# Layer norms, score matmuls, head and tail of a two-layer causal attention and feed-forward kernel

## The edit

- POOL computes a negated mean and normalises with the pair (add, multiply) where it had (subtract, multiply). It takes the inverse deviation and the tiles of the second norm at steps 3 and 4 of slot 1, ahead of a mask, where it had them at step 6 behind one; those of the first norm stand at steps 6 and 10 of slot 0, behind the mask of step 9. The masks themselves move by a step or so.
- The transpose of the first norm (`xn_t`) goes from step 3 to step 6 of slot 1, behind `max_t`; `vproj`, `attn_t` and `fr` move by one or two steps. DVE's and ACT's steps follow.
- The maxima's rows go to the end of each 64-row half of `aug`, with rows of zeros (against ones) between, so `pass1` multiplies 61 rows where it had 48 and `pass2` 64 where it had 51.
- Head: the first sequence is loaded by tile, DVE normalises unit 0 and does two splitting subtractions of it, some memsets come later, an exponential of one column runs first on ACT, and the terms of Q are sent without waiting for those of K.
- Tail: DVE normalises the last unit and does its last addition in two halves, each stored when done.

```diff
-AUG_ROWS = TERM_ROWS + PARTS
 HALF = 64
+MAX_ROW = HALF - PARTS
...
-    [(3, "vproj", 0, 0), (4, "max_t", -1, 3), (6, "attn_t", -2, 0), (10, "oproj", -2, 0)],
-    [(3, "xn_t", 2, 0), (4, "max_t", 0, 0), (9, "fx_t", -2, 0), (11, "fk", -2, 0)],
-    [(3, "fr", -2, 0), (4, "max_t", 0, 1), (8, "fv", -2, 0), (11, "qproj", 2, 0)],
+    [(2, "vproj", 0, 0), (4, "max_t", -1, 3), (8, "attn_t", -2, 0), (10, "oproj", -2, 0)],
+    [(4, "max_t", 0, 0), (6, "xn_t", 2, 0), (9, "fx_t", -2, 0), (11, "fk", -2, 0)],
+    [(1, "fr", -2, 0), (4, "max_t", 0, 1), (8, "fv", -2, 0), (11, "qproj", 2, 0)],
     [(2, "onat", -1, 0), (4, "max_t", 0, 2), (7, "onat", -1, 1), (10, "kproj", 2, 0)],
...
-            load_x(0, x_in[0])
+            for t in range(TILES):
+                sp.dma_start(x_sb[:, t * DM:(t + 1) * DM], xr[0][:, t, :]).then_inc(x_tile[t], 16)
...
-                sp.wait_ge(part0, due(sp, (v + 1) * 2))
-                sp.wait_ge(part1, due(sp, (v + 1) * 2))
-                sp.wait_ge(part2, due(sp, (v + 1) * 2))
...
-                for side, t0, n, part, step in TERM_RUNS:
+                for at, (side, t0, n, part, step) in enumerate(TERM_RUNS):
+                    if at % PARTS == 0:
+                        sp.wait_ge(part0, v * 2 + side + 1)
+                        sp.wait_ge(part1, v * 2 + side + 1)
+                        sp.wait_ge(part2, v * 2 + side + 1)
...
-                    row = HALF * par + TERM_ROWS
+                    row = HALF * par + MAX_ROW
...
-            for b in range(BATCH):
+            for b in range(BATCH - 1):
...
-            sp.wait_ge(out_done, 16 * BATCH)
+            b = BATCH - 1
+            for n in range(2):
+                sp.wait_ge(x_half, n + 1)
+                at = b * SEQ + n * (SEQ // 2)
+                sp.dma_start(orr[b][:, 2 * n:2 * n + 2, :],
+                             x_sb[:, at:at + SEQ // 2].rearrange("p (t d) -> p t d", d=DM)).then_inc(out_done, 16)
+            sp.wait_ge(out_done, 16 * (BATCH + 1))
...
-                    last = pe.matmul(out[:, n_, :], aug[row:row + TERM_ROWS, 0, pair, qt * P:(qt + 1) * P],
-                                     aug[row:row + TERM_ROWS, 1, pair, 0:length], start=True, stop=True)
+                    last = pe.matmul(out[:, n_, :], aug[row:row + MAX_ROW, 0, pair, qt * P:(qt + 1) * P],
+                                     aug[row:row + MAX_ROW, 1, pair, 0:length], start=True, stop=True)
...
-                                     aug[row:row + AUG_ROWS, 1, pair, kt * P:(kt + 1) * P],
-                                     aug[row:row + AUG_ROWS, 0, pair, kt * P:SEQ], start=True, stop=True)
+                                     aug[row:row + HALF, 1, pair, kt * P:(kt + 1) * P],
+                                     aug[row:row + HALF, 0, pair, kt * P:SEQ], start=True, stop=True)
...
+            act.wait_ge(warm_set, 1)
+            act.activation(warm[:, 1:2], warm[:, 0:1], ACT.Exp)
             act.wait_ge(setup, SETUP)
...
                     for i in range(STEPS):
                         exps(*pass2_group(u, s), i)
                         if s == 0:
-                            if i == 3:
+                            if i == 2:
                                 take(u, "vproj", 0)
                             if i == 4:
                                 take(u - 1, "max_t", 3)
-                            if i == 6:
+                            if i == 7:
                                 take(u - 2, "attn_t", 0)
                             if i == 10:
                                 out_copy(u - 1, 1)
                         if s == 1:
-                            if i == 1:
+                            if i == 2:
                                 cast_part(u + 1, 0, 0)
-                                cast_part(u + 1, 0, 1)
-                            if i == 2:
-                                take(u + 2, "xn_t", 0)
                             if i == 4:
                                 take(u, "max_t", 0)
+                                cast_part(u + 1, 0, 1)
+                            if i == 6:
+                                take(u + 2, "xn_t", 0)
                             if i == 8:
                                 take(u - 2, "fx_t", 0)
                                 cast_part(u + 1, 1, 0)
-                            if i == 10:
+                            if i == 11:
                                 cast_part(u + 1, 1, 1)
                         if s == 2:
                             if i == 0:
                                 take(u - 2, "fk", 0)
-                            if i == 2:
+                            if i == 1:
                                 take(u - 2, "fr", 0)
                             if i == 4:
                                 take(u, "max_t", 1)
...
+            dve.memset(zero_t[:, :], 0.0).then_inc(setup, 1)
+            dve.memset(warm[:, 0:1], 0.0).then_inc(warm_set, 1)
             dve.memset(fx[:, 0:1], 0.0).then_inc(setup, 1)
             dve.memset(eps_t[:, :], EPS).then_inc(setup, 1)
             dve.memset(mhalf[:, :], -0.5).then_inc(setup, 1)
 
-            for par in range(2):
-
-                ones = slice(HALF * par + HALF // 2, HALF * (par + 1))
-                dve.memset(aug[ones, 1, :, :].rearrange("p a n -> p (a n)").bitcast(F32), TWO_MINUS_ONES).then_inc(setup, 1)
-            dve.wait_ge(x_in[0], 16)
...
+                if v == 0 and which == 0:
+                    for par in range(2):
+
+                        ones = slice(HALF * par + HALF // 2, HALF * (par + 1))
+                        dve.memset(aug[ones, 1, :, :].rearrange("p a n -> p (a n)").bitcast(F32), TWO_MINUS_ONES).then_inc(operands_set, 1)
 
             def first_stats(v, t):
...
+            def normalise(v, which, x, t):
+
+                if not active(v) or (v, which) not in ((0, 0), (UNITS - 1, 1)):
+                    return
+                if t == 0:
+                    dve.wait_ge(ln_rstd[which], v + 1)
+                    dve.wait_ge(made["fx_t" if which else "xn_t"], v)
+                tile = slice(t * P, (t + 1) * P)
+                dve.tensor_scalar(xn[which][:, tile], x[:, tile], mv[which][:, t, 0:1], rstd[which][:, t:t + 1],
+                                  ALU.subtract, ALU.mult).then_inc(ln_done[which], 1)
+
+            def first_normalise(v, t):
+
+                if active(v):
+                    normalise(v, 0, x_at(v), t)
+
+            def first_rest(v, k, side):
+
+                if v != 0:
+                    return
+                half = slice(side * SEQ, (side + 1) * SEQ)
+                dve.wait_ge((part0, part1)[k], due(dve, v * 2 + (side + 1)))
+                if k == 0:
+                    dve.tensor_tensor(qk_rest[:, half], qk_rot[:, half], parts[:, 0, side, :], ALU.subtract).then_inc(rest0, 1)
+                else:
+                    dve.tensor_tensor(parts[:, 2, side, :], qk_rest[:, half], parts[:, 1, side, :],
+                                       ALU.subtract).then_inc(part2, 1)
+
...
+                if v == UNITS - 1:
+                    dve.wait_ge(taken["fv"], UNITS)
+                    for n in range(2):
+                        half = slice(n * (SEQ // 2), (n + 1) * (SEQ // 2))
+                        dve.tensor_tensor(x_at(v + BATCH)[:, half], gated[:, half], x_mid[:, half], ALU.add).then_inc(x_half, 1)
...
-                            if i == 4:
+                            if i == 2:
                                 mean_var(u + 2, 0)
                             if i == 7:
                                 rotate_cos(u + 1, 1)
+                                first_normalise(u + 2, 0)
+                                first_normalise(u + 2, 1)
+                                first_normalise(u + 2, 2)
+                                first_normalise(u + 2, 3)
                         if s == 1:
+                            if i == 0:
+                                add_attn(u - 2)
                             if i == 1:
-                                add_attn(u - 2)
-                            if i == 2:
                                 stats(u - 2, 1, x_mid, 0)
                                 stats(u - 2, 1, x_mid, 1)
                                 stats(u - 2, 1, x_mid, 2)
                                 stats(u - 2, 1, x_mid, 3)
-                            if i == 3:
+                            if i == 2:
                                 mean_var(u - 2, 1)
+                            if i == 5:
+                                first_rest(u + 1, 0, 0)
+                            if i == 6:
+                                normalise(u - 2, 1, x_mid, 0)
+                                normalise(u - 2, 1, x_mid, 1)
+                                normalise(u - 2, 1, x_mid, 2)
+                                normalise(u - 2, 1, x_mid, 3)
+                            if i == 8:
+                                first_rest(u + 1, 0, 1)
+                            if i == 9:
```

(138 more changed lines are left out.)

## What the kernel has to compute

```python
x = x + attn_a(layernorm(x))      # causal softmax(Q K^T / sqrt(8)) V, then W_O
x = x + ffn(layernorm(x))         # sigmoid(xr W_r^T) * (relu(xk W_k^T)^2 W_v^T)
x = x + attn_b(layernorm(x))      # the same with RoPE and the scale 1/sqrt(128)
x = x + ffn(layernorm(x))
# layernorm: (x - mean) / sqrt(var + 1e-5) over the 128 channels
# xr = mu_r*x + (1-mu_r)*x_prev, xk likewise; x_prev is x one token earlier
```

## Baseline

| | before |
|---|---|
| time, median of 3 runs | 785.2 us (781.47 to 786.5) |
| profiled execution, its own time / its span | 781.0 us / 779.3 us |
| mean granted TensorE clock | 0.919 |
| PE busy | 665.1 us (85%) |
| DVE busy | 530.1 us (68%) |
| ACT busy | 498.3 us (64%) |
| POOL busy | 499.1 us (64%) |
| chain that ended last, by engine | PE 52%, DVE 16%, POOL 15%, issue 6%, the DMA queue 4%, ACT 4%, DMA 4% |

### Its profile

One profiled execution on the slowest core, in us unless ns is written; L12 is line 12 of the kernel. 1 busy time (PEld: TensorE's weight loads), 2 busy tenths in 40 slices (PEclk: granted clock), 3 DMA queues, 4 the chain that ended last, 5 costly groups with the idle time before them and its releaser, 6 DMA issues.

```text
span 779.3 us, 16852 instructions
## 1 busy us (share of the span) xinstructions
PE 665.1 (85%) x5440; PEld 300.7 (39%) x5440; DVE 530.1 (68%) x2427; ACT 498.3 (64%) x1073; POOL 499.1 (64%) x829
## 2 busy tenths in 40 slices
PE   2489898989898998979797997979799798989855
PEld 0123343434343444434343443434344343434333
DVE  3187785968678695959587694867769486777220
ACT  1247876877777786767576675767677586666710
POOL 7254757485857667685948768495786848554522
PEclk9999998999899999999798897979999797999975
DMA  6422313113131313223132322303232221310200
GB/s 199 141 77 70 124 43 112 55 51 116 41 106 44 123 44 124 70 94 80 43 103 70 124 70 94 77 25 124 69 124 71 94 76 46 104 42 24 83 13 13
DMA packets 52375, 62.36 MB, mean 80 GB/s; under 512 B 5056, under 2 KB 38720, under 8 KB 52160
## 3 DMA queue, kind: packets, MB, share of 16 engines
q1 hardware_dynamic: 52288, 61.30, 26.9%
HBM read 29.03 MB, written 27.26 MB: 72 GB/s over the span
## 4 chain that ended last, share of the span: by engine, by line
PE 52%; DVE 16%; POOL 15%; issue 6%; SPq 4%; ACT 4%; DMA 4%; POOLq 0%; ACTq 0%; DVEq 0%
PE pv L378 12%; PE p L346 10%; DVE spill L683 9%; POOL xn L878 7%; PE shared L450 7%; PE p L362 5%; PE shared L406 4%; PE shared L458 4%; SPq L298 3%; DMA aug<-nmax_t 3%; POOL rstd L869 2%; PE shared L411 2%; PE shared L443 2%; PE shared L465 2%; DVE bn L698 2%
## 5 line engine op out<-in xcount | busy, mean ns | idle before, releaser
L683 DVE CUSTOM_DVE_ANT_0 spill<-p,causal 128x128 bf16<-128x128 f32 (+3 forms) x1024 | 443.0, 485 | 183.2 <-PE p L346 180.7
L531 ACT ACTIVATE probs<-p 128x512 f32<-128x512 f32 (+2 forms) x768 | 364.3, 525 | 81.1 <-PE p L362 76.2
L346 PE MATMUL p<-aug 48*128 48x128 bf16 (+3 forms) x1024 | 242.3, 323 | 16.5 <-DMA aug<-terms 8.7
L362 PE MATMUL p<-aug 51*128 51x512 bf16 (+3 forms) x1024 | 235.4, 319 | 7.3 <-DMA aug<-nmax_t 6.3
L858 POOL TENSOR_SCALAR_AFFINE_SELECT probs<-probs 128x512 f32<-128x512 f32 x256 | 161.2, 637 | 97.4 <-ACT probs L531 97.3
L378 PE MATMUL pv<-probs,v_aug 128*32 128x512 f32 (+3 forms) x2048 | 198.0, 460 | 0.0
L346 PEld LDWEIGHTS p<-aug 48*128 48x128 bf16 x1024 | 71.6, 97 | 206.6 <-DVE rmax L683 123.4
L683 DVE DVE_READ_ACCUMULATOR2_ANT rmax<- 128x1 f32 x1024 | 84.5, 83 | 0.0
L362 PEld LDWEIGHTS p<-aug 51*128 51x128 bf16 x1024 | 72.8, 97 | 25.7 <-DMA aug<-nmax_t 10.8
L378 PEld LDWEIGHTS pv<-probs,v_aug 128*32 128x32 f32 x2048 | 41.2, 110 | 56.7 <-issue 48.1
L450 PE MATMUL shared<-fx,w_mix 128*128 128x512 f32 x64 | 52.3, 965 | 3.9 <-ACT fx L584 3.0
(11 more groups left out here) (65 smaller groups left out, 694.5 us busy)
## 6 DMA issues: line engine op xcount, KB each, us to landing
aug<-terms SPq DMA_DIRECT2D x128, 192.0 KB, 3.5
terms<-parts SPq DMA_DIRECT2D x32, 384.0 KB, 3.1
terms<-parts SPq DMA_DIRECT2D x32, 256.0 KB, 3.2
terms<-parts SPq DMA_DIRECT2D x32, 128.0 KB, 3.1
aug<-nmax_t SPq DMA_DIRECT2D x256, 3.0 KB
qk_sw<-qk SPq DMA_DIRECT2D x16, 256.0 KB, 3.7
x_sb<-in_x SPq DMA_DIRECT2D x8, 256.0 KB, 5.8
out<-x_sb SPq DMA_DIRECT2D x8, 256.0 KB, 3.0
```

The lines of the kernel that those rows point to most:

```text
L346: last = pe.matmul(out[:, n_, :], aug[row:row + TERM_ROWS, 0, pair, qt * P:(qt + 1) * P], aug[row:row + TERM_ROWS, 1, pair, 0:length], sta ...
L362: last = pe.matmul(p2[:, i % RING, m * width:(m + 1) * width], aug[row:row + AUG_ROWS, 1, pair, kt * P:(kt + 1) * P], aug[row:row + AUG_RO ...
L531: act.activation(dst, src, ACT.Exp).then_inc(exp_done, 1)
L683: last = dve.tensor_tensor_reduce(out=spill[:, g % 2, GH * P * (qt * (qt + 1) // 2) + j * length:GH * P * (qt * (qt + 1) // 2) + (j + 1) * ...
```

## Measured

The kernel now needs 6.6% less time.

| | before | changed |
|---|---|---|
| time, median | 783.34 us (780.51 to 786.5, 4 runs) | 731.53 us (728.54 to 734.62, 4 runs) |
| span of the profiled execution | 779.3 us | 732.8 us |
| mean granted TensorE clock | 0.919 | 0.957 |
| PE busy | 665.1 us | 634.9 us |
| POOL busy | 499.1 us | 458.9 us |

The ratio is 0.9338, with a 95% interval of 0.9281 to 0.9395. The spans differ by 46.5 us. PE issues the same 5440 matmuls in both; its busy time fell by 30.2 us and its idle time (span less busy) from 114.2 to 97.9 us, by 16.3 us. So two thirds of the gain show as matmuls that take less time, not as waits that are gone.

What follows compares the result with a forecast made beforehand. The prediction took two TensorE waits, 53 us together, to hold back the steady part. Waits 35 us, clock 14 us and ends 9 us made 58 us at best, taken as 50 us for collisions: 735 us, range 705 to 765 us.

Steps and rivals of the forecast that it cites:

- two shared steps of TensorE: Steady part: the second norm's transpose waits 28.4 us for POOL's tiles, the maxima's transpose 24.9 us behind ScalarE's copy.
- the earlier start alone: POOL's second norm, moved ahead of a mask, would shorten TensorE's wait even if the pair were no cheaper; no size given.
- 35 us from the waits: Steady part: of 53 us in the two waits, 35 us gained, some turning into waits for maxima and exponentials.
- 14 us from the clock: Projections after the pause: the clock gives back up to 1.8 us a body, half of that counted over 16 bodies.
- the pair costs as little as a selection, 0.29 us a tile: POOL's (add, multiply) tiles: estimated from a same-size selection, 1.2 us for four instead of 3.1 us.
- more rows bring nothing: Score matmuls: more rows change no number of columns, so they were given no gain.
- 9 us at both ends: Head and tail: table load of 1.28 us, about 2 us of normalising at each end, plus halves, earlier terms, splits.
- the 2 us of normalising in the head: Head: about 2 us of normalising was to leave the path, part of the 9 us for both ends.
- The danger, 800 us by new waits of about 4 us a body: Steady part: moved masks and maxima reach TensorE later, holding it once more per body; chance of slower 0.04.

## Review

### Why the prediction came out near the time

The main cause of the measured 51.8 us is POOL's pair. In the changed kernel with only the old pair put back the time was 784.02 us, against 731.53 us with the new one: the pair is worth 52.5 us there, in the kernel before alone 25.5 us (756.87 us). A tile fell from 0.80 to 0.45 us, four tiles from 3.1 to 1.74 us, and POOL's tiles stand on the path that ends last. In the changed kernel the pair takes 22.2 us off TensorE's idle time (120.1 to 97.9 us) and 26.5 us off its busy time (661.4 to 634.9 us).

**That two shared steps of TensorE, which wait for POOL's tiles and for ScalarE's copy of the first norm, bound the steady part: right for the kernel before, with two faults in the reading.** The two waits held 53.3 us, and with the pair alone they fell to 33.3 us. But 6.9 us of them were one wait in the tail, which the prediction counted again at the ends. And the second wait was no matter of the copy: the copy was late because ScalarE first had to cast what POOL rotated, for which it stood idle for 3.92 us in the body looked at.

**That the earlier start alone would still gain, by a shorter wait, if the pair were no cheaper: wrong, and the step that failed.** The moved steps alone took 795.12 us, 12.7 us more than before. The waits for the tiles and for the copy went from the steady part, but others came. In the kernel before the split of the maxima stood behind the same rotation of POOL and ended only 0.56 us before the copy, so with the copy out of the way TensorE waited for the maxima. The new order puts the tiles of both norms, in the second layer the rotation too, a split of the maxima and two masks into one row of POOL work on the path that ends last, and the last mask of that row is a new wait. With the old pair the waits for maxima and masks held 58.4 us (30.3 and 28.1) in place of the 46.4 us of the steady part; in the changed kernel they hold 35.3 us. The prediction had taken 18 us off its sum for waits of that kind. With the new pair the same steps brought 5.4 us (751.48 against 756.87 us), and by the traces not as shorter waits: TensorE's idle time rose by 5.8 us and its busy time fell by 10.6 us.

**35 us from the waits and 14 us from the clock: each mis-sized, the sum close by luck.** Between head and tail TensorE's idle time fell by 10.9 us, and the busy time of its unchanged number of matmuls by 28.5 us. The clock's term rested on a misreading: the prediction says that the projection behind the second norm takes 1.96 us "in a body that paused less", but the two bodies that it compares paused alike, 3.52 and 0.49 us in one, 3.50 and 0.62 us in the other. The projection shows the clock all the same: its four matmuls take 3.75 us at the lower level (1.2 GHz, a granted clock of 0.50) and 1.96 us at the upper one (2.4 GHz, 1.00), and over the whole kernel that group fell from 52.3 to 42.2 us, while the granted clock rose from 0.919 to 0.957. The Trainium skill ("TensorE: Matmul & The Clock Gate", in its part on the clock gate) has the slow level as the default that activity releases. This trace agrees as far as it goes: in one body of the kernel before the clock fell behind 3.50 us in which TensorE stood, to 0.50 from 381.0 to 390.0 us, and was at 1.00 from 391.0 us, while matmuls ran with hardly a gap. Shorter waits alone did not bring the clock back: with the pair alone in the kernel before, TensorE's idle time fell by 21.3 us and its busy time by 2.8 us. What brought it back in the changed kernel stays open, but for the share of the rows.

**That the pair costs as little as a selection, 0.29 us a tile: too low.** It measured 0.45 us. Four tiles take 1.74 us and not 1.2 us.

**That more rows bring nothing: wrong.** With only the rows changed the kernel took 774.88 us against 782.7 us, an interval of 0.8 to 1.2% for the gain, with the clock at 0.927 against 0.919 and no shorter wait for POOL. Taking them out of the changed kernel gave 739.3 us, 7.8 us more, but there the intervals overlap. In both kernels TensorE's busy time was 7 us less with more rows. What makes the clock fall less often with more rows in use was not isolated.

**9 us at both ends: nearly right.** The traces show 2.5 us in the head and 4.6 us in the tail. The table load went off the path, but the 2 us of normalising in the head did not come: VectorE's four tiles took 3.49 us there, no less than POOL's 3.12 us before, and the transposes behind them started 0.8 us later. In the tail they took 1.11 us, the 2 us less that were forecast, and the clock gave 1.7 us of the 4.6 us.

**The danger, 800 us by new waits of about 4 us a body: the mechanism came true, for the steps alone,** with 795.12 us and 58.4 us of such waits over 16 bodies, and only the cheaper pair turned it. In all, the total met 735 us because an overrated step, the moved schedule, and two underrated ones, the clock and the rows, offset each other. Starting from the kernel before with pair and steps together (751.48 us), 20 us are left to the changed kernel; rows (7.9 us) and ends (7.1 us by the traces) explain 15 us of them, if they simply add, and 5 us stay unassigned.

### What to carry to other kernels

Add up what a serial engine has to do between the last input and the result that TensorE waits for; moving work earlier on that engine only changes the name of the wait if the work stays ahead of another result that is also due. Before counting a wait as gone, look what would end next at that step: here the maxima were ready 0.56 us before the copy that the wait of 3.5 us was put down to. The same 1.4 us of four tiles brought 25 us in one order of steps and 44 to 52 us in the other: test an operation and an order together as well as apart, and split each result into idle and busy time of TensorE. And a pause of TensorE can cost more than its length, as the matmuls behind it may run at the lower level of the clock; how much cannot be read off one body, for here the same pause left one projection at 1.96 us and another at 3.75 us.

### What was unexpected of the hardware

- On POOL a 128x128 float32 tile with two operands per row takes 0.80 us with (subtract, multiply) and 0.45 us with (add, multiply). With the old pair put back into the changed kernel it took 0.79 us again.
- Score matmuls over 61 and 64 rows instead of 48 and 51, the additional ones zero in one operand, made the kernel 1.0% faster; the granted clock of the profiled execution went from 0.919 to 0.927 (all runs: 0.923 to 0.929, against 0.913 to 0.926).
- VectorE's four normalising tiles took 3.49 us in the head (9.45 to 12.94 us; 1.34 to 1.90 us each, overlapping), while POOL set 32 rows of `aug` twice (9.11 to 12.80 us), and 1.11 us in the tail with POOL idle (0.34 us each). That one held up the other is argued from the overlap, and was not isolated. The Trainium skill ("SBUF — State Buffer", in "Who interferes with whom") lets VectorE's `tensor_scalar` in its two-port mode and a POOL instruction block each other. The two durations of this trace, 3.49 and 1.11 us, fit that.
